# Two transformer layers over 32 sequences: the first query and key product moved from the fourth head slot to the third, with new banks

### Which function is being tuned?

```python
# layer 0
nx = _ada_rmsnorm(x, time_emb, w_norm1, ...)            # scale and shift from the condition
q = (nx @ wq + bq).reshape(b, s, 16, 16); k, v likewise
q = q * c + _rotate_half(q) * si; k = k * c + _rotate_half(k) * si
probs = softmax(einsum('bshd,bthd->bhst', q, k) / sqrt(16))
x = x + einsum('bhst,bthd->bshd', probs, v) @ wo + bo
nx = _ada_rmsnorm(x, time_emb, w_norm2, ...)
x = x + (gelu(nx @ w_gate) * (nx @ w_up)) @ w_down
# layer 1
h = _sln(x, ...); q, k, v from h @ Wqkv.T + bqkv        # layer norm, gamma and beta from the condition
h1 = (softmax(q k^T) / 16 @ v) @ Wp.T + bp + x
out = _sln(h1, ...) + h1
```

### What does the change do?

In steps 3 to 34, for jobs of layer 0, TensorE makes the first query and key product in slot 2 ahead of the two gate products, and no longer in slot 3; ScalarE adds its bias ahead of the two gelus of slot 2. The cosine product moves from slot 4 to slot 3, ahead of the low part of the attention output, and the high and low parts move from slot 5 to slot 4. The stack of the next job is copied ahead of the residual's load. Layer 1's part moves too. The banks are given anew; jobs of the opening keep the old order. In the opening the first half of weight block 1 is subtracted ahead of the first maximum, and weight block 2 is loaded later.

```diff
--- before.py
+++ after.py
@@ -74,8 +74,10 @@
 SMALL = 2048
 
 
-LONG_BANKS = {"mB": 2, "V": 0, "d0": 1, "d1": 2, "o0": 0, "o1": 1, "G0": 2, "G1": 0, "oT": 1, "q0": 0, "U0": 2, "mA": 2, "out": 1,
-              "U1": 0, "G2": 2, "G3": 1, "U2": 0, "U3": 1, "TB": 2, "q1": 0, "TA": 2}
+LONG_BANKS = {"mB": 2, "V": 0, "d0": 1, "d1": 2, "o0": 0, "o1": 1, "q0": 2, "G0": 0, "G1": 1, "oT": 2, "U0": 0, "mA": 2, "out": 1,
+              "U1": 2, "G2": 0, "G3": 1, "U2": 2, "U3": 1, "TB": 0, "q1": 2, "TA": 0}
+OPEN_BANKS = {"mB": 2, "V": 0, "o0": 0, "o1": 1, "oT": 1, "q0": 0, "mA": 2, "out": 1, "TB": 2, "q1": 0, "TA": 2}
+OPENING = {"mB": 1, "V": 2, "o0": 0, "o1": 0, "oT": 0, "q0": 3, "mA": 2, "out": 0, "TB": 0, "q1": 3, "TA": 4}
 SHORT_BANKS = {"mB": 2, "q0": 2, "o0": 0, "o1": 1, "q1": 2, "mA": 1, "oT": 0, "V": 1, "TA": 2, "out": 0}
 MADE_AFTER = {"mA": 0, "mB": 1, "o0": 2, "o1": 2, "oT": 2, "out": 2, "q0": -1, "q1": -1, "TA": -2}
 
@@ -231,6 +233,8 @@
                 return 1
             if name == "V":
                 return (SHORT_BANKS if j > SHORT else LONG_BANKS)[name]
+            if j <= OPENING.get(name, -1):
+                return OPEN_BANKS[name]
             return (SHORT_BANKS if name in MADE_AFTER and short(j + MADE_AFTER[name]) else LONG_BANKS)[name]
 
         def bank(j, name):
@@ -517,14 +521,17 @@
                             ffn_out(i - 4, 1, 1)
                         if on(i - 2):
                             o_turn(i - 2)
-                    if sl == 2 and on(i - 3, 0):
-                        gate(i - 3, 0)
-                        gate(i - 3, 1)
+                    if sl == 2:
+                        if on(i + 1, 0):
+                            project_qk(i + 1, 0)
+                        if on(i - 3, 0):
+                            gate(i - 3, 0)
+                            gate(i - 3, 1)
+                        if on(i + 1, 1):
+                            project_qk(i + 1, 0)
                     if sl == 3:
                         if on(i - 2):
                             turn_attn(i - 2)
-                        if on(i + 1):
-                            project_qk(i + 1, 0)
                         if on(i - 3, 0):
                             up(i - 3, 0)
                     if sl == 4:
@@ -943,8 +950,6 @@
             def second_step():
                 for sl in range(SLOTS):
                     maxima(1, sl)
-                    if sl == 0:
-                        low_half(1, 0)
                     if sl == 1:
                         times_cos(2, 0)
                     if sl == 2:
@@ -1017,6 +1022,8 @@
                             sumsN(i - 4)
                         if i == B - 1:
                             low_w1(0)
+                        if on(i + 1, 1):
+                            qk1_lower(i + 1, 0)
                     if sl == 3:
                         if on(i - 4, 0):
                             moments(i - 4, 2, n.msN, False)
@@ -1025,15 +1032,15 @@
                             moments(i + 2, 0, n.msA, True)
                         if on(i - 3, 0):
                             gate_up(i - 3, 0)
+                        if on(i + 1, 0):
+                            times_cos(i + 1, 0)
                         if on(i - 2):
                             attn_low(i - 2)
                     if sl == 4:
-                        if on(i + 1, 1):
-                            qk1_lower(i + 1, 0)
                         if on(i - 3, 0):
                             hid_lower(i - 3, 0)
                         if on(i + 1, 0):
-                            times_cos(i + 1, 0)
+                            qk_lower(i + 1, 0)
                         if on(i - 2):
                             add_res(i - 2)
                     if sl == 5:
@@ -1041,8 +1048,6 @@
                             sumsB(i - 2)
                         if on(i - 3, 0):
                             gate_up(i - 3, 1)
-                        if on(i + 1, 0):
-                            qk_lower(i + 1, 0)
                         if i == B - 1:
                             low_w1(1)
                     if sl == 6:
@@ -1165,6 +1170,7 @@
             times_cos(0, 1)
             gain_and_shift()
             qk_lower(0, 1)
+            low_half(1, 0)
             maxima(0, 0)
             net_mods(1)
             maxima(0, 1)
@@ -1413,14 +1419,15 @@
                         high_w1(0)
                     if i == SHARED and sl in (1, 2):
                         high_half(3, sl - 1)
-                    if sl == 2 and on(i - 3, 0):
-                        gelu(i - 3, 0)
-                        gelu(i - 3, 1)
-                    if sl == 3:
+                    if sl == 2:
                         if on(i + 1, 0):
                             qk_bias(i + 1, 0)
+                        if on(i - 3, 0):
+                            gelu(i - 3, 0)
+                            gelu(i - 3, 1)
                         if on(i + 1, 1):
                             qk1_higher(i + 1, 0)
+                    if sl == 3:
                         if on(i - 2):
                             attn_high(i - 2)
                     if sl == 4:
@@ -1428,12 +1435,12 @@
                             take_m(i, 0)
                         if on(i - 3, 0):
                             hid_higher(i - 3, 0)
+                        if on(i + 1, 0):
+                            qk_higher(i + 1, 0)
                     if sl == 5:
                         if on(i - 3, 0):
                             gelu(i - 3, 2)
                             gelu(i - 3, 3)
-                        if on(i + 1, 0):
-                            qk_higher(i + 1, 0)
                         if i == B - 1:
                             high_w1(1)
                     if sl == 7:
@@ -1753,9 +1760,9 @@
                 if i == B + 1:
                     sp.wait_ge(n.out_made, B)
                     load_w1(2)
-                load_res(i - 1)
                 if on(i + 1):
                     build_stack(i + 1, 0)
+                load_res(i - 1)
 
             def short_step(i):
                 if on(i):
@@ -1806,9 +1813,6 @@
             build_stack(0, 1)
             swap(1, 1)
             load_x(3)
-            sp.wait_ge(split_l[0], 2)
-            sp.wait_ge(row_made, 1)
-            sp.dma_start(stage[2], w_all[2]).then_inc(staged[2], 16)
             build_stack(1, 0)
             max_rows(0, 0)
             swap(2, 0)
@@ -1819,6 +1823,9 @@
             sp.dma_start(gs_rows, gs_part[0:B, :, :].rearrange("b t n -> b (t n)")).then_inc(gs_stored, 16)
             build_stack(2, 0)
             max_rows(1, 0)
+            sp.wait_ge(split_l[0], 2)
+            sp.wait_ge(row_made, 1)
+            sp.dma_start(stage[2], w_all[2]).then_inc(staged[2], 16)
             swap(3, 0)
             build_stack(2, 1)
             swap(3, 1)
```

### Where does the old version spend its time?

The page is one execution under the profiler, slowest core; times in us unless marked ns, Lnnn a source line. Parts: engine busy times, 40 slices in busy tenths (PEclk is TensorE's granted clock), DMA queues, the critical chain, the costliest instruction groups (busy, mean ns, idle before and its releaser), DMA issues.

```text
span 1842.4 us, 45205 instructions
## 1 busy us (share of the span) xinstructions
PE 1774.2 (96%) x17232; PEld 1458.5 (79%) x17232; DVE 1390.9 (75%) x2529; ACT 1330.1 (72%) x2125; POOL 442.2 (24%) x387
## 2 busy tenths in 40 slices
PE   7789999999999999999999999999999999999996
PEld 6568888888888888888888888888777777777774
DVE  5787777777777777777777776666888888888886
ACT  3477777677767776777677767776878787878774
POOL 1223232322232323232323232100111111111112
PEclk8799999999999999999999999999999999999998
DMA  7644444444435444434444444435777777777773
GB/s 175 147 88 84 93 82 87 88 93 82 87 88 93 81 90 94 87 81 89 94 88 84 86 95 96 81 76 97 137 142 150 140 149 143 149 147 145 138 144 76
DMA packets 133591, 196.59 MB, mean 107 GB/s; under 512 B 21569, under 2 KB 57953, under 8 KB 132994
## 3 DMA queue, kind: packets, MB, share of 16 engines
q1 hardware_dynamic: 131858, 191.73, 52.6%
q10 hardware_dynamic: 1520, 1.97, 0.7%
HBM read 49.86 MB, written 25.23 MB: 41 GB/s over the span
## 4 chain that ended last, share of the span: by engine, by line
PE 46%; issue 31%; DMA 9%; SPq 5%; POOL 4%; DVE 3%; ACT 2%; ACTq 0%; POOLq 0%; DVEq 0%
PE d_banks L289 11%; PE d_banks L290 9%; PE d_banks L291 9%; DMA stack<-qk_hl 8%; PE o_bank L375 6%; PE s_pair L343 5%; SPq L1696 5%; PE d_banks L295 3%; PE t_pair L364 3%; DVE mx L740 1%; POOL rstdb L1557 1%; ACT qk_hl L1291 1%; POOL qk_sw L1590 1%; POOL gated L1590 1%; DMA x_in<-mid_n 0%
## 5 line engine op out<-in xcount | busy, mean ns | idle before, releaser
L740 DVE TENSOR_REDUCE mx<-s_pair 128x4 f32<-128x1024 f32 x508 | 621.4, 1223 | 242.7 <-PE s_pair L343 238.2
L1240 ACT ACTIVATE probs<-t_pair 128x1024 f32<-128x1024 f32 x508 | 521.2, 1026 | 279.6 <-PE t_pair L364 272.2
L289 PE MATMUL d_banks<-nbh,wh 128*128 128x256 f32 x1024 | 299.0, 292 | 0.7 <-DVE qk_hl L900 0.7
L343 PE MATMUL s_pair<-stack 48*128 48x256 f32 x2032 | 258.3, 333 | 35.1 <-DMA stack<-qk_hl 23.7
L290 PE MATMUL d_banks<-nbh,wl 128*128 128x256 f32 x1024 | 287.9, 281 | 0.0
L291 PE MATMUL d_banks<-nbl,wh 128*128 128x256 f32 x1024 | 286.9, 280 | 0.0
L375 PE MATMUL o_bank<-probs,val 128*17 128x256 f32 x4096 | 274.3, 386 | 2.7 <-ACT probs L1240 2.7
L343 PEld LDWEIGHTS s_pair<-stack 48*128 48x128 f32 x2032 | 153.2, 187 | 115.3 <-DMA stack<-qk_hl 32.3
L289 PEld LDWEIGHTS d_banks<-nbh,wh 128*128 128x128 f32 x1024 | 192.6, 188 | 32.8 <-issue 28.7
L364 PE MATMUL t_pair<-stack 49*128 49x256 f32 x2032 | 204.2, 279 | 0.8 <-ACT probs L1240 0.6
L290 PEld LDWEIGHTS d_banks<-nbh,wl 128*128 128x128 f32 x1024 | 192.7, 188 | 0.0
(11 more groups left out here) (142 smaller groups left out, 3761.2 us busy)
## 6 DMA issues: line engine op xcount, KB each, us to landing
stack<-qk_hl SPq DMA_DIRECT2D x753, 128.0 KB, 4.7
qk_sw<-qk SPq DMA_DIRECT2D x256, 64.0 KB, 2.0
x_in<-in_x SPq DMA_DIRECT2D x32, 256.0 KB, 3.2
x_res<-in_x SPq DMA_DIRECT2D x32, 256.0 KB, 2.5
mid<-x_rowed SPq DMA_DIRECT2D x32, 256.0 KB, 4.8
mid_n<-x_nrm SPq DMA_DIRECT2D x32, 256.0 KB, 3.3
x_in<-mid_n SPq DMA_DIRECT2D x32, 256.0 KB, 6.4
x_res<-mid SPq DMA_DIRECT2D x32, 256.0 KB, 5.6
```

Source lines behind the costliest of these rows:

```text
L289: mm(o, ah, bh, start=start and k == 0, stop=False, skip_group_check=True)
L343: last = mm(banks[par][:, q * S:(q + 1) * S], stack[p0:p0 + ROWS, r, sl, 0, q * P:(q + 1) * P], stack[p0:p0 + ROWS, r, sl, 1, :], start=Tr ...
L740: V.tensor_reduce(mx[:, half, :, s::HALF].rearrange("p q c -> p c q"), pair[:, :, :].rearrange("p c (q k) -> p c q k", q=TT), AX_X, ALU.ma ...
L1240: A(probs[:, g % 2, :, h:h + 2, :].rearrange("p k j q -> p j k q"), pair[:, :, :].rearrange("p c (k q) -> p c k q", k=TT), ACT.Exp, scale= ...
```

### How long did it take before?

| what | value |
|---|---|
| time, median of 3 runs | 1843.82 us (1842.76 to 1845.31) |
| the profiled execution's own time | 1844.2 us |
| its span | 1842.4 us |
| granted TensorE clock, mean | 0.986 |
| TensorE (PE) busy | 1774.2 us, 96% |
| VectorE (DVE) busy | 1390.9 us, 75% |
| ScalarE (ACT) busy | 1330.1 us, 72% |
| GpSimd (POOL) busy | 442.2 us, 24% |
| chain that ended last | PE 46%, issue 31%, DMA 9%, SPq 5%, POOL 4%, DVE 3%, ACT 2% |
| spacing of the 12 matmuls of one 128 by 512 product in a long step | 0.12 us (591.5 to 592.3 us and elsewhere) |
| in the opening, subtraction of half a weight block (line 927) on the chain | 1.13 us at 64.65 us |
| in the opening, TensorE's wait for the first stack | 3.56 us, until 39.83 us |

### What was predicted before the run?

The prediction took TensorE to bound the long steps, running without a gap except at slot 0. Its terms summed as 1843.8 - 18 + 32 - 2 = 1856 us; it predicted 1855 us, between 1833 and 1867 us.

### Faster or slower?

Slower: a run takes 1.3% more time than it did.

The changed kernel takes 1867.21 us, the median of four runs (1867.08 to 1869.05), beside 1844.09 us (1842.76 to 1845.31) for the kernel before on the same chip: a ratio of 1.0128, 95% interval 1.011 to 1.0145. It is 23.1 us slower. The direction is the one that was forecast, at twice the size.

The account below looks back on a forecast made before the run.

Parts of the forecast that it names:

- The stack's wait goes, -18 us: Slot 0: product's chain comes about one slot (some 4 us) earlier, ending TensorE's 0.65 us wait a step; 18 us over 28 steps.
- A new wait in slot 4, +32 us: Slot 4: VectorE ends the low part at about 600.65, not 599.27; TensorE waits about 1.15 us a step, 32 us over 28.
- ScalarE, nothing: The sum held no term for ScalarE; its bias was only said to come forward by about one slot, some 4 us.
- Nothing for the four steps that prepare layer 1 jobs: Both per-step terms were counted over the 28 steps that prepare layer 0 jobs; no term covered layer 1's steps.
- The opening, -2 us: Opening: a 1.13 us subtraction leaves the chain and some DMA traffic leaves the first stacks, giving back about 2 us.
- The strongest way to a faster kernel: VectorE reaches the low part in time, moments or maximum running ahead: 1824 us; faster by over 0.2% had chance 0.20.
- The claim that the lag is counted from slot 3's scores: Slot 4's lag counts from slot 3's scores, 1.42 us later, so a shorter wait at slot 0 does not absorb it.

### Why was the prediction wrong in size?

The main cause, outright: the changed kernel loses because VectorE finishes the low part of the attention output too late for TensorE, which stands still for about 0.9 us in slot 4 of each of 28 steps. The query and key product that moved stands ahead of slot 3's scores, so VectorE's list in slot 3 starts 1.4 us later, and it is one instruction, the cosine product, longer. With the moments moved into idle time and the cosine product put behind the low part, all else unchanged, the kernel took 1839.2 us where the changed one took 1867.2 (0.9971 and 1.0128 of the kernel before on their own chips). The cosine product behind the low part was enough for most of it, 1846.7 us (1.0020).

The forecast was 1855 us, by the sum -18 + 32 - 2 = +12; measured were +23. The steps that failed are sizes and a missing term: the loss in slot 4 was 38 us and not 32, four steps that were put at nothing lost 4 us, and the opening did not give back its 2 us. Term by term:

- **The stack's wait goes, -18 us: right.** The next job's stack now lands before slot 0; the wait went from 17.1 to 0.6 us in 1000 us, and slot 7, which it ends, from 5.27 to 4.54 us. 0.73 us in 28 steps are 20 us.
- **A new wait in slot 4, +32 us: right in mechanism, 6 us too small.** It was argued that slot 3's scores, and VectorE's maximum with them, start 12 matmuls (1.42 us) later, that VectorE then works 5.0 us up to the end of the low part, and that TensorE has to stand still for about 1.15 us. The trace after has 4.82 us from the maximum's start to the low part's end, and the idle time ahead of the maximum at 3.58 us for 2.16, the 1.42 us more. The turn of the maxima, where TensorE needs the low part, came 1.19 us later within slot 4 than before. But slot 4 grew by 1.28 us in the usual step and by 1.36 in the mean of all 28, 38 us. The 6 us are 1 for 1.19 instead of 1.15, 2.5 for the 0.09 us by which the output product started later behind the turn, and 2.3 for irregular steps. In two of these the cosine product, now ahead of the low part, waited 0.41 us for the DMA of the swap, so that TensorE waited 1.34 us; in one of the two the clock then fell, and slot 4 took 1.8 us more than usual, 0.5 for the wait and 1.3 at the lower clock.
- **ScalarE, nothing: wrong, yet free here.** Its bias now stands ahead of the gelus and waits for the product, the two table loads of 1.28 us and the gelus follow, and the exponential of slot 3 ends 1.4 us nearer to its reader, so that the transposed scores wait: 0.28 us up to the weighted values. In the changed kernel this lies inside the 1.19 us, of which the profile therefore names only 0.84 to TensorE's wait for the low part. It costs time once the low part is no longer late: with the moments moved and the cosine product behind, slot 4 took 5.0 us, 0.28 over the 4.71 of before.
- **Nothing for the four steps that prepare layer 1 jobs: missed, +4 us.** Only 28 steps were counted. In the others the product now stands just ahead of the turn of the attention output, in the same bank, which waits 1.3 us each time for two ScalarE and two VectorE instructions. With the old order and banks in these steps alone, 5.3 us of waits fell to 0.7.
- **The opening, -2 us: did not come.** Where the long steps set in (slot 2 of step 3) the changed kernel is at 113.73 us and the kernel before at 113.06: 0.7 us later, not 2 earlier. The subtraction did move off the chain into VectorE's idle time at 36.4 us, but another subtraction, at 48.44 us, took 1.79 us where the kernel before took 0.68. In the traces of the seven kernels with this opening that moment varies from 111.1 to 114.0 us, so no effect of the opening is shown either way.

Together these are 38.1 - 20.2 + 4.0 + 0.7 = 22.6 us. Slots 2 and 3 of the 28 steps add 1.1 and the short steps at the end take 0.8 off, which gives the 22.9 us by which the two profiled spans differ. Each figure is from one trace of each kernel; the 0.7 and the 0.8 are no larger than what the traces vary by there.

The strongest way to a faster kernel had been that VectorE reaches the low part in time. It does not by itself, but it did when its order was changed: that is the 1839.2 us above. The claim that the lag is counted from slot 3's scores also held: the gain at slot 0 did not shorten the wait, and 0.73 us were gained and 1.35 lost in the same step.

That the new bank of the maxima's turn was not the main cause could be read from the kernel, as the output product 0.12 us behind needs the low part too; giving the turn another bank took slot 4 from 5.99 to 5.80 us only. The Trainium skill bears on one thing that showed when the moments alone were moved into slot 2's idle time (1861.3 us where 1839 were expected). There, in one step, the cosine product, which reads two tiles of SBUF, began 0.73 us after GpSimd's sine product and ended 0.55 us after it, 1.11 us long for 0.69. By "SBUF — State Buffer", section "Who interferes with whom", a VectorE instruction with two SBUF inputs contends with a GpSimd instruction that reads SBUF, and one with at most one SBUF input does not. The traces agree in both halves: in the changed kernel the low part, which reads PSUM and one SBUF tile, took 0.68 or 0.69 us beside the same product of GpSimd in all 28 steps.

### What carries over to other kernels?

Moving work ahead of a slot's own scores shifts everything that starts from them. Add up what each in-order engine then has to do until the next engine needs its last result, also on the engine that seems to have room: 2.9 us of VectorE's idle time in slot 3 lay ahead of the very instructions that came late. When such a move costs time, reorder the consumer's list before giving up the move: put what the busiest engine waits for first, ahead of anything that itself waits for a DMA, as the cosine product does, and put work without a deadline into the idle time ahead of the late start. And look at the few steps where another layer or form takes over; there the same line of code has other neighbours.

### What did the runs show of the hardware?

- VectorE and GpSimd on SBUF hold each other up. A 128 by 512 product or subtraction of VectorE with both inputs in SBUF that started inside a product of GpSimd ended 0.55 us after it, however long before that end it had begun: at 605.68 against 605.13 us with the moments moved, and in the changed kernel 613.77 against 613.22 (1.17 us for 0.69), 50.23 against 49.68 (1.79 us for 0.68). The 27 subtractions of line 928 that started so in the changed kernel all ended 0.54 to 0.56 us after GpSimd's product. Where VectorE's began first, at 610.04 us, GpSimd's, begun at 610.25, took 1.60 us for 1.28. The Trainium skill, "SBUF — State Buffer", calls the shared pair of ports an exclusive lock in its section "SBUF: two separate sides". The traces agree: a rule of shared bandwidth would not put the ends at the same 0.55 us.

```profile
612.60 1.17 DVE L928 TENSOR_TENSOR hid_l<-gated,hid_h 128x512 fp32r<-128x512 f32 x1
```

```profile
611.92 1.30 POOL L1590 TENSOR_TENSOR qk<-qk,qk_sw 128x512 f32<-128x512 f32 x1
```

- A wait of 1.3 us can be followed by a lower clock, and mostly is not. In one step of the changed kernel TensorE waited 1.34 us for the low part, until 387.13 us; its 128 by 256 matmuls then took 0.41 us for 0.28, and the granted clock, by stretches of 2 us (engines' busy time, clock, DMA), fell to the lower of the two levels, 1.2 GHz, for about 3 us. Slot 4 took 7.77 us there for the usual 5.99.

```profile
383.00:385.00 2.00, 1.86 (x24) 1.43 (x26) 1.79 (x9) 1.80 (x4) 0.94 (x2) 1.00 0.55 164
385.00:387.00 2.00, 0.79 (x16) 0.20 (x8) 1.59 (x4) 1.25 (x2) 1.71 (x2) 1.00 0.10 26
387.00:389.00 2.00, 1.87 (x9) 1.86 (x10) 1.78 (x2) 0.89 (x3) 1.79 (x2) 0.55 0.00 0
389.00:391.00 2.00, 2.00 (x13) 2.00 (x13) 1.77 (x4) 0.53 (x1) 0.00 (x0) 0.60 0.04 12
```

In another step of the same trace TensorE also waited 1.34 us for the low part, until 238.07 us, and the clock stayed at 1.00; slot 4 took 6.49 us:

```profile
236.00:238.00 2.00, 0.73 (x16) 0.14 (x7) 1.59 (x4) 1.18 (x2) 1.71 (x2) 1.00 0.00 1
238.00:240.00 2.00, 1.93 (x16) 1.92 (x17) 1.86 (x2) 0.94 (x3) 1.73 (x2) 1.00 0.01 2
```

It also stayed there behind a wait of 1.38 us for the low part in step 3, behind the four waits of 1.3 us in steps 31 to 34, and behind one of 1.65 us with the moments moved. In the nine other stretches of 100 us between 200 and 1200 us the mean clock was 1.00. What set the one case apart is open.
